# Another merge order for the six step sequences of a two-layer attention and expert kernel

### What is the reference?

```
x = x + L0_xattn(layernorm(x), ctx)   # 8 heads of 64, softmax(q k) v, Wo, bo
x = x + L0_ffn(layernorm(x))          # scaled rms norm, gate, top 4 of 16 experts:
                                      #   h = t @ w1 + b1;  s = swiglu(h);  y = s @ w2 + b2
                                      #   acc = acc + route[..., e] * y
x = x + L1_xattn(layernorm(x), ctx)   # 16 heads of 8
x = x + L1_ffn(x)                     # softmax gate, top 2 of 8 experts, h = silu(x @ W1[e]) @ W2[e]
```

### What does the change do?

Only the table changes. Each digit still occurs as often as before, and each stream keeps its own order.

```diff
-MERGE = ("000000000000000000000000000000000000001000001001011110110010011110111122211110122111222211112222"
-         "221112212112221222222222122222112222221222222122221222222212212202122200101031011310333333033033"
-         "333000333300300033033333330003033303303303333303333033333330333333003013333103301441404444444440"
-         "144014440414444144444144444414444414144444144144414144141441441114114444144444414414441444444444"
-         "444114444414444414441444455544515551115555555555555555555555555554555555555555555555555555555555"
+MERGE = ("000000000000000000000000000000000000001010000101111001100101110010111122211110211112222211112222"
+         "221112121222121122212212222212222222122212222222222112222222222002212221001031011303133333300333"
+         "330330033330030033300300033333300033333033333303333303333330333330033033113303301441404441404144"
+         "444404404444144144441444444144444144414441444414411411441114444411111444444444444414441444444444"
+         "441444144414444144414444151445551455455515555555555555555555555555555555555555555555555555555555"
...
```

### What does the profiler show before the change?

One profiled execution on the slowest core, in us unless ns is written; L12 is line 12 of the kernel. 1 busy time (PEld: TensorE's weight loads), 2 busy tenths in 40 slices (PEclk: granted clock), 3 DMA queues, 4 the chain that ended last, 5 costly groups with the idle time before them and its releaser, 6 DMA issues.

```text
span 290.9 us, 6333 instructions; the slowest of 8 cores (289.5 to 290.9 us)
## 1 busy us (share of the span) xinstructions
PE 267.7 (92%) x1987; PEld 207.1 (71%) x1987; DVE 209.1 (72%) x578; ACT 172.1 (59%) x424; POOL 78.3 (27%) x72
## 2 busy tenths in 40 slices
PE   7998777998999978889999699999999999999994
PEld 3742454444788755558887586777989899999994
DVE  0526679698787979999989777888555868555553
ACT  2566958879866755887758744678423433333430
POOL 2134037676575554521455220000000100000000
PEclk9999999999999999999999999999999999999999
DMA  6999300000000000000000000000000000000000
GB/s 183 279 310 336 117 2 0 0 1 3 1 2 0 3 1 0 3 0 2 2 1 3 0 0 3 0 2 1 2 2 0 3 36 0 2 3 0 1 2 36
DMA packets 2080, 9.81 MB, mean 34 GB/s; under 512 B 240, under 2 KB 384, under 8 KB 1536
## 3 DMA queue, kind: packets, MB, share of 16 engines
q1 hardware_dynamic: 2048, 9.41, 10.4%
HBM read 8.88 MB, written 0.52 MB: 32 GB/s over the span
## 4 chain that ended last, share of the span: by engine, by line
PE 77%; DVE 11%; issue 5%; ACT 5%; POOL 1%; DVEq 0%; ACTq 0%; POOLq 0%
PE ps L682 20%; PE ps L448 10%; PE ps L449 8%; PE ps L450 8%; PE ps L595 7%; PE ps L500 4%; DVE x L1004 3%; PE ps L545 3%; PE ps L645 3%; PE ps L527 2%; PE ps L455 2%; DVE mx L810 2%; PE ps L634 2%; PE ps L625 2%; ACT kp L720 2%
## 5 line engine op out<-in xcount | busy, mean ns | idle before, releaser
L796 ACT ACTIVATE work<-ps 128x512 f32<-128x512 f32 x64 | 38.5, 603 | 61.9 <-PE ps L450 59.8
L682 PEld LDWEIGHTS ps<-w_sb,work 128*128 128x128 f32 x512 | 65.6, 191 | 7.5 <-issue 3.2
L682 PE MATMUL ps<-w_sb,work 128*128 128x128 f32 x512 | 67.3, 276 | 0.3 <-DVE x_in L1023 0.3
L1012 DVE SCALAR_TENSOR_TENSOR work<-work,ps 128x512 f32<-128x512 f32 x64 | 42.6, 681 | 21.7 <-ACT work L796 21.5
L1079 POOL TENSOR_TENSOR work<-work 128x512 f32<-128x512 f32 x32 | 40.9, 1278 | 40.4 <-ACT work L784 40.4
L1004 DVE SCALAR_TENSOR_TENSOR x<-ps,r,x 128x128 f32<-128x128 f32 x128 | 35.9, 343 | 5.5 <-PE ps L595 4.3
L595 PEld LDWEIGHTS ps<-w,work 128*128 128x128 f32 x256 | 32.1, 191 | 9.0 <-issue 7.7
L595 PE MATMUL ps<-w,work 128*128 128x128 f32 x256 | 35.1, 280 | 2.1 <-POOL work L1079 2.1
L781 ACT ACTIVATE work<-work 128x512 f32<-128x512 f32 x32 | 20.3, 633 | 24.0 <-DVE work L991 24.0
L1052 POOL TENSOR_TENSOR rs<-vv,minus_half 128x4 f32<-128x4 f32 (+1 forms) x8 | 9.7, 1214 | 87.2 <-DVE vv L867 84.3
L991 DVE TENSOR_SCALAR work<-ps,packed 128x512 f32<-128x512 f32 x32 | 23.8, 744 | 3.9 <-PE ps L450 3.9
(11 more groups left out here) (142 smaller groups left out, 471.2 us busy)
## 6 DMA issues: line engine op xcount, KB each, us to landing
work<-w SPq DMA_DIRECT2D x1, 2048.0 KB, 16.7
w_sb<-w SPq DMA_DIRECT2D x1, 2048.0 KB, 24.7
work<-w10T SPq DMA_DIRECT2D x1, 1024.0 KB, 10.9
w<-w20T SPq DMA_DIRECT2D x1, 1024.0 KB, 19.5
ex<-qk SPq DMA_DIRECT2D x1, 512.0 KB, 3.8
ctx_t<-ctxT SPq DMA_DIRECT2D x2, 256.0 KB, 7.6
x_in<-x SPq DMA_DIRECT2D x2, 256.0 KB, 8.9
pt<-vo SPq DMA_DIRECT2D x1, 512.0 KB, 7.3
```

What stands on the lines that cost most here:

```text
L682: mm = pe.matmul(BANK[yb][:, P * s:P * s + P], s1[:, j % 4, P * s:P * s + P], w21_sb[:, j, :], start=(c == 0 and s == 0), stop=(c == C1 - ...
L796: act.activation(th1[:, j % 2, :], BANK[b], ACT.Tanh, scale=0.5).then_inc(th1_ready[t], 1)
L1012: dve.scalar_tensor_tensor(out=s1[:, j % 4, :], in0=th1[:, j % 2, :], scalar=1.0, in1=BANK[hb], op0=ALU.add, op1=ALU.mult).then_inc(free[h ...
```

### How long did it take before?

| | |
|---|---|
| median of 3 runs | 292.5 us (292.42 to 293.0) |
| profiled execution, own time | 292.52 us |
| its span, slowest core | 290.9 us (cores 289.5 to 290.9) |
| TensorE matmul busy | 267.7 us, 92% |
| VectorE busy | 209.1 us, 72% |
| ScalarE busy | 172.1 us, 59% |
| GpSimd busy | 78.3 us, 27% |
| chain that ended last | PE 77%, DVE 11%, issue 5%, ACT 5%, POOL 1% |

### What did the forecast say?

TensorE was taken to bound the kernel, so an order could only win or lose its idle time. Terms 1.6 + 0.3 - 0.6 = 1.3 us took 292.5 to 291.2 us, range 288.6 to 294.0.

### Faster or slower?

Run time went down by 0.65%.

The new order took 291.05 us (median of 14 runs, 290.53 to 292.39), the old one 292.81 us beside it; the ratio is 0.9935, 95% interval 0.9909 to 0.9961. So it is faster, by 0.65% as the ratio has it. Two of the old order's 14 runs stood in the chip's slower state, which the ratio leaves out; the median of the other 12 is 292.63 us, 1.6 us above the new order. The profiled execution took a span of 289.6 us on its slowest core (288.2 to 289.6), against 290.9 us.

The account below looks back on a forecast made before the run.

Parts of the forecast that it names:

- the passage to tile 1's experts and the stretch behind it: Passage after tile 0's first experts, and 120 to 140 us: v1.1 moves ahead of a 1.16 us wait; 0.3 us gain.
- output steps spent early: Tile 0's last first-layer experts: PV0 steps spent earlier leave them without filling; loss of 0.6 us together with the crowded group.
- crowded group: Late among tile 0's second experts: each transposition must wait for two copies; loss of 0.6 us together with early PV0 steps.
- The first term: Tile 1's keys, 40 to 60 us: new order goes at three waits, 3.3 us in all; half given, about 1.6 us gain.
- the stretch from 120 to 140 us as bound by VectorE: VectorE, busy 18.93 of 20 us, is close to the bound, so an order can give little; within the 0.3 us gain.
- The other side: Tile 0's later route delays its first experts, early PV0 steps wait for VectorE: 1.5 us cost, 294.0; slower than 0.2%: 0.33.

### Why was the prediction right, and why its sum was not?

**The main cause.** The new order is faster by 0.65% because it takes away waits of TensorE at three places. One of them was traded for a wait that brings the clock down; with that wait filled by products that nobody reads, the kernel was faster by 1.1%. Run alone, the order of the first 84 steps brings 0.57 us by its marks and took 291.8 us; the order of steps 181 to 262, the first experts of tile 1 woven with tile 0's second attention, brings 0.81 us and took 291.64 us (the old order 292.38 us beside both; by the times alone neither is clear of the noise, by the marks both are: ahead of its first changed step the second kernel is within 0.01 us of the old order); around the start of the second layer's experts another 0.40 us appear, which was read from the traces and not run alone. The passage between the two tiles' experts takes 0.41 back. Within the new order the parts are 0.58 - 0.41 + 0.82 + 0.40 = 1.39 us at the fifth accumulation of tile 0's second layer; at the last accumulation it is 1.45. (All of these are medians of eight cores in one profiled execution, counted from a mark ahead of the change. The median times differ by 1.6 us, 292.63 against 291.05, and by 1.3 us if the old order's later 292.38 us is taken.)

**The direction and the total were right, the total by luck.** It was forecast that TensorE bounds the kernel, so that an order can only win or lose its idle time, and that 291.2 us come out, from 1.6 us of gain at tile 1's keys, 0.3 us in the passage to tile 1's experts and the stretch behind it, and 0.6 us of loss from output steps spent early and a crowded group later. The time is 291.05 us, and the first sentence is borne out: every part of the gain that could be traced is idle time of TensorE. But where 1.6 us stood, 0.58 were measured; the passage and the stretch behind it, early output steps included, brought -0.41 + 0.82 = 0.41; the crowded group cost nothing that can be seen; and 0.40 us came where no term stood. The errors cancel.

**The first term was mis-sized: 1.6 us forecast, 0.58 measured.** The forecast gave the first stretch half of three waits of 3.3 us. The first went altogether and the others became 1.21 and 0.22 us, so 1.9 us of them did go, and with them a later one of 0.95 us in front of the transposed route (L567). What was missed: the gate and the seventh key product use the same bank. With two products drawn in front of the gate nothing was left behind it, and the key product waited 1.40 us for VectorE to empty the bank. At its end the granted clock fell to 1.2 GHz for 3.4 us on seven of eight cores. With the clock kept at 2.4 GHz this stretch gains 2.12 us, with the drop 0.58. The waits that the profile lists up to tile 0's sixth expert (4.4 us before, 2.8 after) explain 1.6 of the 2.12; the other 0.5 lies in gaps that no row names and stays open.

**The low clock costs 1.5 us, and this is shown in three ways.** In the profiled execution of the new order one core kept 2.4 GHz. From the start of the gate's eviction to the end of that of tile 1's first expert it took 58.20 us, the seven others 59.71 to 59.79; at the last accumulation it was 1.4 us ahead of their median. The 14 executions of the new order agree: the 22 cores with a mean clock of 1.000 had a median span of 287.6 us, the 86 at 0.991 to 0.994 one of 288.9, and the 4 at 0.986, as a low stretch of twice the length gives, one of 290.2. And with five unread products in that wait, all else the same, no core dropped before the kernel's last microseconds, every mark behind it came 1.5 us earlier, and the kernel took 289.49 us against 291.05 (1.4 us less by the ratios to the old order, 0.9886 and 0.9935). The Trainium skill, page "TensorE: Matmul & The Clock Gate", section "What's actually happening", says that the clock is set by how busy TensorE has lately been, to one of two levels, and that this is watched by a counter that runs on its own, whatever the kernel does. By that rule the same program may drop on one core and not on its neighbour, and the trace agrees: seven cores at 0.5, one at 1.0. The order before has the same kind of waits in the same stretch (1.35, 1.25 and 0.71 us) and drops on no core, so their sum is not what decides; what does was not settled here.

**The passage to tile 1's experts: a loss of 0.41 us measured.** The forecast gave the passage and the stretch behind it 0.3 us of gain, ahead of a loss from the early output steps of tile 1's first attention (PV0). It had a step wrong: it said that v1.1, one of the two value products of tile 0's second attention, moves in front of the transposition that waits 1.16 us, but it stood there already, behind its partner v1.0. What the order did was take v1.0 away from there, and that wait is 1.38 us after. The early PV0 steps, for which a loss was forecast, seem to have their part in it: when they alone were put back, or v1.0 alone, tile 1's first expert came no earlier (+0.16 and -0.01 us against the new order), while in the kernel that has the old order from step 84 on nothing was lost. With the output steps put back TensorE is late with tile 0's last two expert outputs, having just made v1.0; with v1.0 put back GpSimd is late with their input. That the two are parallel causes, each enough for the loss, is the reading that fits; the new order with just these two undone was not run.

**The crowded group of PT1 and PV1 steps**, the transpositions and outputs of tile 1's second attention among tile 0's second experts (stream 4), cost nothing that can be seen, where it had a part of the 0.6 us of loss: the gain goes from 1.26 to 1.39 us at the marks around it and is 1.45 at the end. TensorE has no wait for ScalarE there in the trace after.

**The larger part of the gain was forecast as next to nothing.** The forecast read the stretch from 120 to 140 us as bound by VectorE, busy for 18.93 of 20 us. But TensorE waited there three times in a row for the emptying of a bank or for a copy, 0.26, 0.49 and 0.50 us, always because the next product in its own stream needed what other engines had not finished, while products that needed nothing stood behind it. One wait of 0.17 us was left of the three, and 0.81 us stayed won. That VectorE was then busy for 19.38 of 20 us shows that it had had room.

**One stretch had no term.** The forecast said that TensorE idles most at 40 to 60, 100 to 120 and 120 to 140 us. That is not so: it was busy for 17.46 of 20 us in the last of them, but for 16.94 from 160 to 180 us and for 17.14 from 20 to 40. From 160 to 180 us it is busy for 17.90 us after the change, and there most of the 0.40 us that no term counted were won, 0.27 of them by tile 0's first accumulation in the second layer. TensorE's wait for GpSimd at tile 1's last expert output went from 1.63 to 1.39 us there (core 2 of both); the rest stays open.

**The other side**, a tile-0 route so late that the time ends at 294.0 us, came in part: the gate's eviction is 0.47 us later after the change. It was outweighed by more work done ahead of it. With the gate put back in front of the two products the kernel took 292.95 us, as the gate then waited 1.93 us and the clock was low for 6.8 us.

### What carries over to other kernels?

A wait that an order fills is often only handed on: follow the bank to its next user, and see what stands between the two. Look at the granted clock behind every wait of TensorE of more than a microsecond, core by core; where it drops, a few unread products in the wait can be worth as much as the whole reordering, here 1.5 us against 1.45 by the same marks. And cut an order at points where both tables have used the same steps: the parts can be run alone, and here two of them brought alone what they bring in the whole, 0.57 and 0.81 us against 0.58 and 0.82.

### What did the runs show of the hardware?

- TensorE's granted clock fell to 1.2 GHz after waits of 1.21 and 1.40 us with 3.6 us between them, almost all of it matmuls, on seven cores, from 0.1 us before the end of the second wait to 1.0 us behind it. It stayed low for 3.4 us, which cost about 1.5 us. With the gate put back a wait of 1.9 us began 0.6 us behind one of 1.2 us, and on three cores the clock fell in it, 1.0 to 1.2 us before its end.
- How many of the eight cores drop differs by kernel: seven, seven, none and all eight in the profiled executions of the new order, its first stretch alone, the filled wait, and the gate put back; and by execution, five to eight in the 14 of the new order. The new order's times spread over 290.53 to 292.39 us in these, those with the wait filled over 289.38 to 289.51 in 4; that the drop makes the difference is likely, not shown.
- At the low level a value product of 512 columns took 1.12 us against 0.64, and the second matmul of a key product (L449) 0.63 against 0.40.
